# The score blocks of the row maxima in another order over a group's steps

## The diff under test

The order of the twelve blocks in `CHUNKS` is another one. By steps 0 to 11 the widths were 512, 256, 384, 128, 384, 256, 512, 512, 512, 512, 512, 128 and are 384, 128, 512, 256, 384, 256, 512, 512, 512, 512, 512, 128. The first half of the rows (t < 4) is complete after step 6 and no longer after step 3. So the splitting of its maxima on GpSimd moves from step 4 to the end of step 7, their turning on PE from step 6 to step 8, and ScalarE's copy from step 7 to step 9.

```diff
-CHUNKS = [(3, 0), (1, 0), (2, 0), (0, 0),
-          (6, 1), (5, 1), (7, 0), (7, 1), (6, 0), (5, 0), (4, 0), (4, 1)]
+CHUNKS = [(2, 0), (0, 0), (4, 0), (1, 0), (6, 1), (5, 1),
+          (3, 0), (7, 1), (5, 0), (6, 0), (7, 0), (4, 1)]
+HALF_DONE = 1 + max(s for s, (t, c) in enumerate(CHUNKS) if t < TC)
...
-            if s == 6 and not is_last:
+            if s == HALF_DONE + 1 and not is_last:
                 yield "maxima", n + 1, 0
...
                 if half == 0:
-                    pool.wait_ge(max_s, 48 * n + 16)
+                    pool.wait_ge(max_s, 48 * n + 4 * HALF_DONE)
...
-                    if s == 4 and not is_last:
-                        maxima_parts(n + 1, 0)
                     if two is not None:
...
                             put_ids(three, (s - 6,))
+                    if s == HALF_DONE and not is_last:
+                        maxima_parts(n + 1, 0)
...
-                    if s == 7 and n + 1 < NG:
+                    if s == HALF_DONE + 2 and n + 1 < NG:
                         copy_mt(n + 1, 0)
...
-                if s == 6:
+                if s == HALF_DONE + 1:
                     turn_maxima(0, 0)
...
-                    if s == 6 and not is_last:
+                    if s == HALF_DONE + 1 and not is_last:
                         turn_maxima(n + 1, 0)
```

## The computation

```python
x = x + attention(layernorm(x))      # scores q.k / 4 - slope[h] * (i - j), j <= i
# softmax over j, times v, heads joined, @ o_w
y = layernorm(x)
eid = argmax(y @ centroids.T)
alpha = sigmoid(sum(y * centroids[eid]))
h = relu((layernorm(y) * ln_g[eid] + ln_b[eid]) @ w1[eid] + b1[eid])
x = x + y + alpha * (h @ w2[eid] + b2[eid])
```

## Baseline

| | before |
|---|---|
| median of 3 runs | 1094.64 us (1094.05 to 1095.14) |
| profiled execution, its own time | 1095.09 us |
| its span | 1093.3 us |
| PE busy | 958.1 us (88%) |
| VectorE (DVE) busy | 669.9 us (61%) |
| ScalarE (ACT) busy | 458.2 us (42%) |
| GpSimd (POOL) busy | 427.1 us (39%) |
| score blocks for the maxima on PE (L1324) | 234.8 us busy, 43.3 us idle before them |
| their maxima on VectorE (L1039, L1042) | 243.0 and 165.4 us busy |
| share of PE in the chain that ended last | 73% |

### One profiled run, no edit

The page is one execution under the profiler, slowest core; times in us unless marked ns, Lnnn a source line. Parts: engine busy times, 40 slices in busy tenths (PEclk is TensorE's granted clock), DMA queues, the critical chain, the costliest instruction groups (busy, mean ns, idle before and its releaser), DMA issues.

```text
span 1093.3 us, 18554 instructions
## 1 busy us (share of the span) xinstructions
PE 958.1 (88%) x5336; PEld 508.2 (46%) x5337; DVE 669.9 (61%) x2083; ACT 458.2 (42%) x845; POOL 427.1 (39%) x712
## 2 busy tenths in 40 slices
PE   5989899999999899899898999610999999999995
PEld 3555333333434443344343433510576676767663
DVE  4476888888787777777877871520344444444442
ACT  2434166666656466655665657100222222222221
POOL 4444222333265474554654747541122223222221
PEclk9989699999999999999999999755999999999998
DMA  6764644443246509436476038893011111111100
GB/s 208 153 229 142 110 61 60 61 53 56 34 60 93 84 3 117 61 54 67 60 97 79 18 46 325 274 139 61 16 52 43 49 37 51 46 38 43 39 23 0
DMA packets 80551, 88.56 MB, mean 81 GB/s; under 512 B 22443, under 2 KB 64798, under 8 KB 80290
## 3 DMA queue, kind: packets, MB, share of 16 engines
q1 hardware_dynamic: 74468, 75.10, 37.7%
q0 software_dynamic: 6016, 12.63, 4.0%
HBM read 63.80 MB, written 26.25 MB: 82 GB/s over the span
## 4 chain that ended last, share of the span: by engine, by line
PE 73%; DVE 10%; DMA 6%; issue 4%; ACT 2%; POOL 2%; SPq 1%; POOLq 0%; DVEq 0%; ACTq 0%
PE ps L1572 13%; PE ps L1590 12%; PE ps L1396 12%; PE ps L1324 11%; PE ps L1377 8%; PE ps L1272 7%; DVE ps L1039 4%; PE ps L1336 4%; DMA packed_tokens<-arena 4%; DVE mx L1042 3%; PE ps L1435 2%; PE ps L1353 2%; DMA arena<-in_L_attn_x_dram 1%; ACT turned L900 1%; PE ps L1456 1%
## 5 line engine op out<-in xcount | busy, mean ns | idle before, releaser
L945 ACT ACTIVATE arena<-ps 128x1024 f32<-128x1024 f32 (+3 forms) x384 | 298.0, 813 | 160.9 <-PE ps L1377 160.1
L1039 DVE CUSTOM_DVE_ANT_0 ps<-ps,maskF 128x512 f32<-128x512 f32 (+3 forms) x512 | 243.0, 512 | 81.2 <-PE ps L1324 71.4
L1324 PE MATMUL ps<-arena 99*128 99x512 bf16 (+3 forms) x768 | 234.8, 341 | 43.3 <-ACT turned L900 16.6
L1377 PE MATMUL ps<-arena 102*128 102x512 bf16 (+3 forms) x768 | 190.8, 330 | 2.1 <-ACT arena L945 1.2
L1324 PEld LDWEIGHTS ps<-arena 99*128 99x128 bf16 x768 | 73.7, 97 | 247.0 <-DVE mx L1039 86.2
L1042 DVE TENSOR_REDUCE mx<-ps 128x1 f32<-128x512 f32 x256 | 165.4, 686 | 30.7 <-PE ps L1324 29.4
L1396 PE MATMUL ps<-arena 128*32 128x512 f32 (+3 forms) x1536 | 164.2, 500 | 0.0
L1272 PE MATMUL ps<-identF,arena 128*128 128x128 f32 x710 | 105.4, 279 | 62.8 <-DMA arena<-packed_tokens,ids_g 40.3
L756 POOL TENSOR_SCALAR_AFFINE_SELECT arena<-arena 128x512 f32<-128x512 f32 x128 | 81.4, 636 | 201.4 <-ACT arena L945 200.9
L1590 PE MATMUL ps<-arena 128*128 x624 | 147.3, 379 | 1.0 <-ACT arena L992 1.0
L1572 PE MATMUL ps<-arena 128*128 x312 | 142.9, 601 | 1.5 <-DVE arena L1229 1.5
(11 more groups left out here) (116 smaller groups left out, 865.0 us busy)
## 6 DMA issues: line engine op xcount, KB each, us to landing
arena<-qk_parts SPq DMA_DIRECT2D x192, 128.0 KB
arena<-in_L_ffn_w_dram SPq DMA_DIRECT2D x16, 1024.0 KB, 13.6
qk_parts<-arena SPq DMA_DIRECT2D x32, 384.0 KB, 2.5
packed_tokens<-arena SPq DMA_DIRECT2D x8, 1026.0 KB, 18.0
arena<-in_L_attn_x_dram SPq DMA_DIRECT2D x16, 512.0 KB, 5.3
arena<-mrows SPq DMA_DIRECT2D x96, 4.0 KB, 1.7
b2r<-in_L_ffn_b_dram SPq DMA_DIRECT2D x1, 1024.0 KB
ids_g<-expert_lists SPq DMA_DIRECT2D x39, 0.5 KB, 2.0
```

The lines of the kernel that those rows point to most:

```text
L945: act.activation(probs[s % 3][:, 2 * p:2 * p + 2, c:], ps[:, 2 * p:2 * p + 2, c:], ACT.Exp).then_inc(exp_s, 1)
L1039: dve.tensor_tensor_reduce(src, src, maskF[:, HALF - w:], 1.0, LOW, ALU.add, ALU.max, dst).then_inc(max_s, 1)
L1324: pe.matmul(ps[:, score_bank(n, s, h), 0:chunk_cols(s)], q_aug[u][0:KS, t // 4, h, (t % 4) * P:(t % 4 + 1) * P], k_aug[u][0:KS, h, c * HAL ...
L1377: mm = pe.matmul(ps[:, h, c:], k_aug[u][0:KE, h, kt * P:(kt + 1) * P], q_aug[u][0:KE, half, h, c:], start=True, stop=not (s in DIAG and st ...
```

## A guess before measuring

Between 100 and 700 us PE was taken to bound the kernel, with only its idle gaps to win. 1094.6 - 3 (step 1 wait) + 2 (bunching at VectorE) = 1093.6 us, range 1088.5 to 1098.5.

## Measured

The kernel now needs 0.81% more time.

The changed kernel takes 1102.67 us (median of four runs, 1102.09 to 1105.22), the kernel before 1094.35 us on the same chip. The ratio is 1.0081, 95% interval 1.0063 to 1.0099: slower by 8 us.

A forecast was written before the change was run, and what follows sets the result against it.

The forecast's parts named there:

- only steps 0 to 3 change in width: In each group, 512, 256, 384, 128 columns become 384, 128, 512, 256; PE's columns and VectorE's work stay the same.
- PE's wait at step 1 goes: The 256-wide scores' 0.37 us wait behind four 512-wide blocks on VectorE, 3.3 us in all, should close: about 3 us.
- The wait at step 3 stays: PE's 0.31 us wait for the last block of step 2, 5.5 us in all with its kin, not counted as won.
- 2 us are lost at VectorE: Work bunches at steps 2 and 3 in five groups; the 0.38 us wait grows 0.3 to 0.5 us a group.
- the first maxima's turn moves from step 6 to 8: GpSimd's five small operations leave step 4 and come after step 7's packing, whose chain starts over 1 us sooner.
- so PE should hardly wait: At the later turn of the first maxima in step 8, GpSimd's earlier chain leaves PE almost no wait; no loss counted.
- The range: 1088.5 to 1098.5 us; strongest opposite case 1099 us, bunching and GpSimd's late maxima holding PE 0.5 us in most groups.
- about 33 us: Length given for each of 15 similar groups between 100 and 700 us, with PE's matmuls nearly back to back.

## Looking back

### Why the prediction was wrong

The kernel was forecast at 1093.6 us (1088.5 to 1098.5) and took 1102.67. The main cause of the 8 us by which it is slower than before: the new order completes the maxima of the first half of the rows only after step 6, so the DMA that carries them into the next group's queries is issued 5.3 us later (355.2 instead of 349.9 us before group 7). For groups 7, 9, 11, 13 and 15 this DMA is complete only 7 to 12 us after its first increment has landed, before and after; at group 7 there had been 1.9 us of slack. Now PE stands still for 3.19 us at the start of group 7, its clock falls to half for 10.2 us, and that group takes 41.5 us instead of 37.8. From the start of group 6 to that of group 8 the kernel loses 6.6 us, of 7.0 us between the two spans. With the old order of blocks and only the maxima made late the kernel was slower by 1.2% (1.0082 to 1.0163); with the new widths and the maxima at the old time its ratio was 0.9996 (0.9970 to 1.0022).

Point by point:

- Said: only steps 0 to 3 change in width, and PE's wait at step 1 goes, 3 us. Right: the 3.3 us of the 256-wide blocks are gone, and from the start of group 1 to that of group 6 the kernel gains 1.5 us. That stretch took 164.4 us in all four traces with the new order and 165.9 us in all three with the old one.
- Said: the wait at step 3 stays, and in the groups with residual and row statistics 2 us are lost at VectorE. Right in kind: step 3 waits 4.6 us where it waited 5.5, and the 384-wide blocks, by the timeline those of step 4, wait 3.1 us where they waited 0.8. All waits for maxima went from 15.4 to 13.7 us, a net gain of 1.7 where 1 was forecast. The groups with residual and statistics that no pause or half clock touched (5, 9, 11 and 13) took 38.1 us where they took 37.9, 0.24 us more each; 0.3 to 0.5 had been forecast.
- Said: the first maxima's turn moves from step 6 to 8, GpSimd is done in time, "so PE should hardly wait". This is the step that failed. PE did not wait for GpSimd. But the reasoning followed the maxima only as far as their turn and left out the rest of their way: ScalarE's copy, the DMA, its landing, and the start of the next group that needs it. A median landing of 1.7 us stood on the page for this DMA, and even the view's longest, 4.7 us, left out the pieces that mattered; by their increments the three for group 7 were complete 14.2 us after issue.
- The range was built from waits at VectorE and GpSimd. It held no term for a pause that is paid twice. A pause put into the unchanged kernel at the same place, by three tiny loads and with nothing else altered, came out longer (11.62 us) and brought the same half clock, and the group behind it took 3.1 us more.
- At the start of group 0 the changed kernel stood 1.6 us behind. That is not shown to come from the order: in four traces with the new order group 0 started between 132.3 and 135.5 us, in three with the old one between 133.9 and 134.7.
- The groups were said to take about 33 us; they take 31 to 38, 34.7 on average. Nothing in the sum hangs on it.

Why the DMA completes late was answered in two steps. The 1 MB store issued right behind it looked guilty and wasn't: with the store moved into the next group the DMA still took 13.7 us from its first landing to its last. The scatter of token numbers into the expert lists was: with its four indirect DMAs moved to the next group the DMA of the maxima for groups 7, 9, 11, 13 and 15 was complete 2.9 to 3.8 us after issue, against 9.8 to 16.9 us in the changed kernel on the same chip, and PE's 5.87 us pause at group 7 was gone. The lateness went with the scatter: now the DMAs for groups 8, 10, 12 and 14 landed 4.6 to 9.0 us after issue or later, where the changed kernel's took 3.0. The scatters themselves need 7.0 to 14.6 us to land in the changed kernel's first trace. The Trainium skill, "DMA: Bandwidth & Descriptors", section "Queues, rings and completion order", says that a DMA's increment of its semaphore lands only after every earlier write of that DMA engine, across its queues. The trace agrees as far as it goes: in the run with the store moved, all 48 packets of 256 bytes of the maxima had been recorded by 357 us and the last landing came at 367.6, while no packet of any queue was recorded between 358 and 370 us. Which earlier write an increment waited for it does not record.

The same move made the whole kernel slower, by 2.0% instead of 1.3%. In its trace VectorE stood still for up to 5.2 us with its operands ready, and group 9 took 45.3 us, 41.2 in the changed kernel on the same chip. That such stops of VectorE come from the scatter is argued from their timing, not shown: the 5.2 us stop began 17 us after the last scatter before it had been issued, and ended at 477.5 us, 0.3 us after that scatter's last recorded landing.

Open stays why the half clock in group 10 lasted 6.8 us instead of 3.4, which goes with 1.1 us lost there, why the clock fell for 13.7 us around the start of group 8 in two variants, at 407.6 and 409.6 us, with no idle time of PE over 0.5 us in the steps just before it, and how much such stretches add to the spread of the runs on the chips of the variants (1097 to 1106 us for the kernel before).

### What to carry to other kernels

When a change delays a small result, follow it to its last reader, through copy, DMA and landing, and compare the slack with the slowest landing of that transfer in the trace and not with the median. See first whether the view has a landing for each of them: here it left out just the slow ones. A small DMA beside a scatter of single elements was complete here 9.8 to 16.9 us after issue and 2.9 to 3.8 us without it; such a DMA wants an issue time ahead of the scatter, or as much slack. A pause of PE in a dense stretch is to be priced with the slow clock behind it, here 3.1 to 4.8 us where it came.

### What the hardware showed unexpectedly

A tiny DMA (4 KB, normally 1.7 us) took 12 us to complete, with the packets of all three pieces recorded within 2 us, and scatters of 4-byte elements from another queue held it up.

After pauses of PE at a group's start (3.19 us in the changed kernel; 2.56, 2.99, 3.31, 4.38, 4.41, 5.87 and 11.62 us in the variants) TensorE ran at the lower clock (0.50 granted, 1.2 GHz) for another 9 to 11 us. In most cases this began inside the pause, in one 1.5 us after it. Such a group, its pause not counted, took 3.1 to 4.8 us longer than in the kernel before, as much again as the shorter pauses. Pauses of 1.13, 1.74 and 2.13 us in the same place were not followed by it. Pauses elsewhere in a group, of 3.17 and 4.68 us, had 6.8 and 3.4 us at the lower level with them, and two of 1.7 us had 6.8 and 3.4 us beginning 2.7 and 1.7 us after they ended; one of 1.85 us had none. The lower level also came without a pause, in group 10 of the unchanged kernel (3.4 us) and around the start of group 8 in two variants (13.7 us).
